# The rotary keys are multiplied ahead of the second pair's maxima

**Profile.** The page is one execution under the profiler, slowest core; times in us unless marked ns, Lnnn a source line. Parts: engine busy times, 40 slices in busy tenths (PEclk is TensorE's granted clock), DMA queues, the critical chain, the costliest instruction groups (busy, mean ns, idle before and its releaser), DMA issues.

```text
span 2696.6 us, 58756 instructions
## 1 busy us (share of the span) xinstructions
PE 2349.2 (87%) x24102; PEld 1576.8 (58%) x24102; DVE 1690.8 (63%) x3980; ACT 1139.8 (42%) x1655; POOL 913.9 (34%) x1092
## 2 busy tenths in 40 slices
PE   5767799996899589999999999999786966888999
PEld 4734577775455445555555555555454654555777
DVE  3787355453778578888888887888555556653111
ACT  3024233331233246666666665666443331333343
POOL 0236123332676254444444444444120003320000
PEclk8569899997899779999999999999897977997999
DMA  3025123222010000000000000000000010000000
GB/s 129 1 87 181 57 86 95 70 79 58 27 37 21 4 1 5 2 5 2 5 2 5 5 2 5 2 5 2 1 1 1 1 45 19 2 2 1 1 9 9
DMA packets 71527, 71.91 MB, mean 27 GB/s; under 512 B 51040, under 2 KB 64480, under 8 KB 68832
## 3 DMA queue, kind: packets, MB, share of 16 engines
q1 hardware_dynamic: 68944, 66.36, 7.5%
q10 hardware_dynamic: 2320, 1.79, 0.2%
HBM read 43.90 MB, written 24.25 MB: 25 GB/s over the span
## 4 chain that ended last, share of the span: by engine, by line
PE 48%; DVE 13%; issue 2%; ACT 1%; POOL 1%; DMA 1%; POOLq 0%; SPq 0%; DVEq 0%; PEldq 0%; another core or an unknown queue 0%; ACTq 0%
PE turned L418 8%; PE values L433 7%; DVE negM L715 6%; PE pair L412 5%; PE pair L1639 4%; PE turned L1621 4%; PE misc L485 3%; PE misc L514 1%; PE turned L588 1%; DVE negM L786 1%; PE misc L466 1%; PE misc L522 1%; PE turned L1539 1%; DVE acc L761 1%; PE turned L1351 1%
## 5 line engine op out<-in xcount | busy, mean ns | idle before, releaser
L688 ACT ACTIVATE PX<-turned 128x1024 f32<-128x1024 f32 (+1 forms) x640 | 616.3, 1002 | 567.3 <-PE turned L418 340.0
L715 DVE TENSOR_REDUCE negM<-pair 128x2 bf16<-128x512 f32 x1024 | 668.9, 693 | 167.1 <-PE pair L412 152.9
L418 PE MATMUL turned<-qs,qk 32*128 32x256 f32 x4096 | 352.0, 402 | 21.6 <-ACT PX L688 16.1
L412 PE MATMUL pair<-kf_bf,qk_bf 32*128 32x256 bf16 x2048 | 324.2, 273 | 13.2 <-DVE negM L715 5.7
L418 PEld LDWEIGHTS turned<-qs,qk 32*128 32x128 f32 x4096 | 248.4, 185 | 78.1 <-issue 65.7
L433 PE MATMUL values<-PX,values_of_heads 128*32 128x256 f32 x4096 | 274.4, 385 | 0.2 <-ACT PX L688 0.2
L906 POOL TENSOR_SCALAR qs<-mix,keep 128x256 f32<-128x256 f32 x160 | 149.1, 940 | 342.1 <-PE turned L418 314.4
L925 POOL TENSOR_TENSOR qk_bf<-mix,head_mask 128x1024 bf16<-128x1024 f32 x80 | 154.3, 1928 | 192.8 <-ACT mix L697 128.2
L412 PEld LDWEIGHTS pair<-kf_bf,qk_bf 32*128 32x128 bf16 x2048 | 132.5, 93 | 141.7 <-DVE negM L715 113.0
L908 POOL TENSOR_SCALAR qk<-mix,head_mask,setup_sum 128x256 f32<-128x256 f32 x320 | 173.7, 551 | 0.0
L433 PEld LDWEIGHTS values<-PX,values_of_heads 128*32 128x32 f32 x4096 | 106.9, 109 | 94.0 <-issue 43.1
(11 more groups left out here) (472 smaller groups left out, 4335.6 us busy)
## 6 DMA issues: line engine op xcount, KB each, us to landing
values_of_heads<-relay_on SPq DMA_DIRECT2D x16, 576.0 KB, 4.2
relay_mixed<-mix SPq DMA_DIRECT2D x8, 640.0 KB, 3.0
PX<-relay_mixed SPq DMA_DIRECT2D x8, 640.0 KB, 4.3
relay_on<-late SPq DMA_DIRECT2D x4, 1152.0 KB, 5.2
relay_on<-mix SPq DMA_DIRECT2D x4, 1152.0 KB, 5.2
relay_v<-V64s SPq DMA_DIRECT2D x4, 1040.0 KB, 5.4
relay_v<-late SPq DMA_DIRECT2D x4, 1040.0 KB, 5.4
V64s<-relay_v SPq DMA_DIRECT2D x4, 1040.0 KB, 7.3
```

What stands on the lines that cost most here:

```text
L412: mm = pe.matmul(PAIR[:, r % 2, t * S:(t + 1) * S], qm_bf[v % 2][strip(r), ORDER[k], t * P:(t + 1) * P], kf_bf[v % 2][strip(r), :], start= ...
L418: mm = pe.matmul(bank[r][:, t * S:(t + 1) * S], km[u % 2][strip(r), ORDER[k], t * P:(t + 1) * P], qs[u % 2][strip(r), k // 2, :], start=t ...
L688: act.activation(PX[:, slot:slot + 2, 0:cols], ST[half][:, :, 0:cols], ACT.Exp, scale=8 ** -0.5).then_inc(done["ex_exped"], 1)
L715: dve.tensor_reduce(negM[:, k // 2, :, 32 * r + SHIFT_ROW[ORDER[k]]], PAIR[:, r % 2, :].rearrange("p (t s) -> p t s", t=NT), X_AXIS, ALU.m ...
```

**Timings so far.**

| | us |
|---|---|
| median of 3 runs | 2700.61 |
| lowest, highest | 2696.01, 2705.03 |
| the profiled execution: its time | 2698.37 |
| its span | 2696.6 |
| busy in the span: TensorE | 2349.2 (87%) |
| VectorE | 1690.8 (63%) |
| ScalarE | 1139.8 (42%) |
| GpSimd | 913.9 (34%) |

**Reference program.**

```python
h = layernorm(x, ln1_g, ln1_b)
qkv = (h @ Wqkv).reshape(Bb, Tt, H, 3 * hd)
q, k, v = (qkv[..., :hd], qkv[..., hd:2 * hd], qkv[..., 2 * hd:])
...
def rope(t):
    t1, t2 = (t[..., :half], t[..., half:])
    return jnp.concatenate([t1 * cos - t2 * sin, t1 * sin + t2 * cos], -1)
q, k = (rope(q), rope(k))
scores = jnp.einsum('bqhd,bkhd->bhqk', q, k) / math.sqrt(hd)
causal = jnp.tril(jnp.ones((Tt, Tt), dtype=bool))
scores = jnp.where(causal, scores, jnp.asarray(-1000000000.0, scores.dtype))
probs = jax.nn.softmax(scores, axis=-1)
attn = jnp.einsum('bhqk,bkhd->bqhd', probs, v).reshape(Bb, Tt, d) @ Wproj
x = x + attn
```

**Patch.** The rotary arithmetic of VectorE becomes a function `rope(k)`. The queries' stays behind both pairs of maxima of step 0. The keys' moves, in step 1, from behind the second pair's maxima to in front of them. TensorE's two waits in rotary units change their semaphore: the keys' projection no longer waits for the queries' sum (`rope_ready`) but for the two products that read `misc` (`rope_step`), and the transposes of the output likewise wait for the keys' products and no longer for their sum (`ex_qk_taken`). The arithmetic is unchanged.

```diff
--- before.py
+++ after.py
@@ -608,7 +608,7 @@
                         mm = pe.transpose(MISC[:, :].bitcast(BF16)[:, t * P:(t + 1) * P], negM[:, 1, t, :], ident_bf[:, :])
                     mm.then_inc(done["ex_max_turned"], 1)
                 if n2 and k == 1 and A.turned:
-                    pe.wait_ge(done["rope_ready"], u + 3)
+                    pe.wait_ge(done["rope_step"], 4 * (u + 2) + 2)
                     for a, (weight, data) in enumerate(A.qk(u + 2)[2:4]):
                         mm = pe.matmul(MISC[:, a * S:(a + 1) * S], weight, data, start=True, stop=True)
                     mm.then_inc(done["ex_qk_projected"], 1)
@@ -638,7 +638,9 @@
                     pe.wait_ge(done["ex_o_copied"], 2 * u)
                     if own:
                         pe.wait_ge(done["ex_shift_ready"], 2 * u + 2)
-                    if n2:
+                    if n2 and A.turned:
+                        pe.wait_ge(done["rope_step"], 4 * (u + 2) + 4)
+                    elif n2:
                         pe.wait_ge(done["ex_qk_taken"], u + 3)
                     if u >= 2:
                         pe.wait_ge(done["ex_added"], u - 1)
@@ -821,6 +823,22 @@
                     else:
                         dve.tensor_tensor(Vn, V, A.v_bias.rearrange("p (h d) -> p h d", d=8).unsqueeze(1).broadcast_to([P, NT, 16, 8]), ALU.add)\
                             .then_inc(done["ex_v_taken"], 1)
+
+            def rope(k):
+
+                if k == 0:
+                    dve.wait_ge(done["ex_q_projected"], u + 3)
+                    if some(u + 2):
+                        dve.wait_ge(done["ex_masked"], u + 2)
+                else:
+                    dve.wait_ge(done["ex_qk_projected"], u + 3)
+                n = 4 * (u + 2) + 2 * k
+                if some(n):
+                    dve.wait_ge(done["rope_ready" if k else "ex_qk_taken"], u + 2 + k)
+                dve.tensor_tensor(pr[:, 0, :], MISC[:, 0:S], c("cos"), ALU.mult).then_inc(done["rope_step"], 1)
+                dve.tensor_tensor(pr[:, 1, :], MISC[:, S:2 * S], c("sin"), ALU.mult).then_inc(done["rope_step"], 1)
+                dve.wait_ge(done["rope_step"], n + 2)
+                dve.tensor_tensor(F[:, k, :], pr[:, 0, :], pr[:, 1, :], ALU.add).then_inc(done["ex_qk_taken" if k else "rope_ready"], 1)
 
             for k in range(4):
                 if k == 0:
@@ -855,22 +873,12 @@
                     for h in (2, 3):
                         dve.tensor_tensor(PG[k % 2][:, h, :], PX[:, k % 2 * 4 + h, :], A.gp(u), ALU.mult)\
                             .then_inc(done["ex_weighted_dve"], 1)
+                if n2 and k == 1 and A.turned:
+                    rope(1)
                 if nx:
                     max_pair(k, 1)
-                if n2 and k in (0, 1) and A.turned:
-                    if k == 0:
-                        dve.wait_ge(done["ex_q_projected"], u + 3)
-                        if some(u + 2):
-                            dve.wait_ge(done["ex_masked"], u + 2)
-                    else:
-                        dve.wait_ge(done["ex_qk_projected"], u + 3)
-                    n = 4 * (u + 2) + 2 * k
-                    if some(n):
-                        dve.wait_ge(done["rope_ready" if k else "ex_qk_taken"], u + 2 + k)
-                    dve.tensor_tensor(pr[:, 0, :], MISC[:, 0:S], c("cos"), ALU.mult).then_inc(done["rope_step"], 1)
-                    dve.tensor_tensor(pr[:, 1, :], MISC[:, S:2 * S], c("sin"), ALU.mult).then_inc(done["rope_step"], 1)
-                    dve.wait_ge(done["rope_step"], n + 2)
-                    dve.tensor_tensor(F[:, k, :], pr[:, 0, :], pr[:, 1, :], ALU.add).then_inc(done["ex_qk_taken" if k else "rope_ready"], 1)
+                if n2 and k == 0 and A.turned:
+                    rope(0)
                 if nx and k == 1 and A.gp is not None:
                     dve.wait_ge(done["maskT_loaded"], 16 * (u + 2))
                     dve.tensor_scalar(negT[(u + 1) % 2], maskT_i, 1.0, -NEG_MASK * 8 ** 0.5, ALU.subtract, ALU.mult).then_inc(done["negT_ready"], 1)
```

**After the run.** Change in run time: -0.6%.

The changed kernel takes 2687.68 us (median of 6 runs, 2681.09 to 2693.14). The kernel before, measured again beside it, takes 2702.93 us (6 runs, 2696.01 to 2705.91). The ratio is 0.994, 95% interval 0.9927 to 0.9954. That is 0.006 x 2702.93 = 16.2 us less, or 12 to 20 us by the interval; the two medians are 15.2 us apart. Its profiled execution took 2689.62 us, with a span of 2687.8.

What follows compares the result with a forecast made beforehand. TensorE was taken to bound the rotary units, its gaps set by VectorE's maxima, products and sum in a row. Removing 12.2 us of gaps and perhaps 1 us in the first units takes 2700.61 to 2687 us, range 2679 to 2695.

Steps and rivals of the forecast that it cites:

- five gaps of TensorE: Rotary units, before the output's transposes: TensorE idles 12.2 us together; the change should remove all of it.
- the first units: First, half-empty units of the pipeline: the change may give another 1 us there.
- the clock: TensorE's granted clock: fewer gaps may mean fewer 20 us stretches at 0.74, each costing about 5 us of work.
- TensorE sets the pace: Rotary units, about 2242 to 2390 us: TensorE is busy 18.45 of 20 us at full clock.
- let the products begin as soon as the keys' projection ended: VectorE, rotary units: products start at about 2315.0, end about 2315.75, before TensorE runs out of work at 2315.93.
- the delayed maxima would cost nothing: VectorE's second-pair maxima end some 0.4 us later, at about 2317.4, still before the next scores near 2318.1 to 2318.6.
- its strongest way to a slower kernel: Denser work or chance puts three more stretches at 0.74, costing 16 us against 12.2 gained: about 2704 us.

**Why the prediction was right, and the term it left out.**

The prediction was 2687 us, 2679 to 2695, and the time is 2687.68. It summed 12.2 us from five gaps of TensorE and 1 us from the first units; the clock stood beside the sum as a possible addition. That the two times are within 1 us is partly luck. The gain came out 2 to 3 us larger than the 13.2 of the sum, and the kernel before, taken as 2700.61 us, was 2.3 us slower when measured again beside the changed one.

**What bounds the rotary units.** These are the pipeline's units, one for each batch entry, that make the rotary form of queries and keys; full units also score and finish other entries. The prediction said that TensorE sets the pace there and has one long gap in each of five units, in front of the transposes of the output, while VectorE makes the second pair's maxima, the two rotary products and their sum in a row. This holds. TensorE waited there 2.44 us in the mean. With the change the gap is gone, and a unit at full clock takes 19.04 us instead of 21.47.

**Which half of the change does it.** The prediction let the products begin as soon as the keys' projection ended and be through before TensorE runs out of work. They were, at 2304.88 against 2305.05 us in the trace. The order is the main part. With VectorE's new order alone, and TensorE waiting for the sums as before, gaps of 0.54 us were left and the stretch from the start of the first full unit to the last addition into x1 went from 144.2 to 127.4 us. With TensorE's new waits alone, 1.98 of 2.44 us were left, and 139.4 us for the stretch. Together they give 125.1.

**What comes back.** It expected that the delayed maxima would cost nothing. They end 0.60 us before the next pair of scores can start, and the unit is shorter by the whole gap, so nothing came back. TensorE still waits 0.4 to 0.6 us in each unit for the maxima of the next step's first pair, as it did in the kernel before where the clock was 1.00.

**The first units.** The 1 us expected there is not seen. From the clearing of the maxima's buffer to the first of the full units the trace has 49.1 us before and 51.0 after. The granted clock differs there, though (0.99 in the six microseconds from 2242 before, in which the first products start, and 0.63 in the six from 2248 after, in which they start there). A kernel with matmuls put into the five gaps, which has the same instructions in the first units as the kernel before, needed 51.7. At best 0.7 us were gained, and single traces do not settle so small a difference.

**The clock.** This is the term that the sum left out, and it was mis-sized at zero: in the traces it is 6.6 us. The kernel before lost that much in three of its units, which took 22.3, 23.5 and 25.2 us where 21.5 is the time at 2.4 GHz. The prediction knew the granted clock of 0.74 in one stretch of 20 us and its price of about 5 us, but named chance beside cause, and its strongest way to a slower kernel had denser work lower the clock. Here the opposite was seen. Twelve matmuls put into the old gap, with everything else left as it was, held the clock at 1.00 through all units and made the kernel 0.3% faster. A gap of 3.08 us put back into the changed kernel, by letting the transposes wait for GpSimd's copy of the keys, let the clock fall in every unit and cost 1.8 us a unit beyond its own length; that kernel took 1.0017 of the time before. In one trace each, gaps of 0.54 us let it fall nowhere, and gaps of 1.98 us in some units.

The main cause of the measured gain (16.2 us by the ratio, 12 to 20 by its interval) is then TensorE's gap behind VectorE's maxima, paid twice in the kernel before: 12.2 us as idle time and 6.6 us as slower work after it. These 18.8 us are nearly the 19.1 by which the stretch of the five units shrank in the two traces; the first units ran 1.9 us longer, which leaves 17.2 us for the stage. The spans differ by less, 8.8 us, because the changed kernel's profiled execution reached the stage 8.7 us later. That part has the same code in all six kernels and began the stage at 2240.8 to 2255.1 us in their traces, so single executions can't be subtracted there.

The page "TensorE: Matmul & The Clock Gate" of the Trainium skill says, in Part 1 under "What's actually happening", that "the default state is throttled, and activity releases the throttle". The traces agree in direction: 1.00 in these units with the gap filled or closed, and 0.74 to 0.91 in part of the windows with gaps of 2.0 and 2.4 us, though others of those windows stayed at 1.00. Its section "HAM oscillation — how this bites in real kernels" tells of a matmul loop in which every tile starts slow since it comes out of a wait. The changed kernel with its transposes waiting for GpSimd shows the same pattern, with transposes of 1.08 instead of 0.63 us behind each gap.

Where the clock fell is seen in one trace of each kernel. For the other executions the mean granted clock of the whole program is on record. It is 0.915 over 27 executions of the kernel before, 0.919 over ten with matmuls in the gaps and 0.9195 over six of the changed kernel. TensorE's clock has two levels, 1.2 and 2.4 GHz, so the time at the lower one is twice (1 - mean clock) times the span. With the gaps filled that comes to some 22 us less than before (standard error about 5), and the trace of the kernel before has 21 us of it in the windows at 0.91, 0.83 and 0.74. So the falls were not peculiar to that trace. For the new order alone it stays open: its six executions have 0.916, with a standard error of 0.0015, which separates it neither from 0.915 nor from 0.919. The ratio of the times does not decide it either. Idle time alone would give 12.2 / 2702.93, a ratio of 0.9955, at the very edge of the interval, and 17.2 us gives 0.9936, inside it.

**What to carry to other kernels.**

Where a shared PSUM bank holds up TensorE, put the few instructions that read the bank ahead of independent work in the reader's queue, and raise the semaphore with the last read, not with what is made of it. Check from the timeline how long the displaced work may wait: here VectorE's maxima had 0.60 us left. Price a repeated gap of TensorE at more than its length when the granted clock is below 1.00 in windows that hold it, and compare the times of whole units, not of whole programs. As the Trainium skill's page "Perfetto Trace Analysis" advises under "Optimization Strategy", one finds the gaps on the engine that matters and then the semaphore that ends them; here that was one row, five waits of TensorE's transposes for VectorE's sum, 12.2 us together.

**What the runs showed of the hardware.**

- Matmuls whose results nobody reads made a kernel faster. With 60 more of them, twelve in each gap, the time fell to 0.997 of before. In the traces the granted clock stayed at 1.00 where it had fallen to 0.74 to 0.91.
- The clock answered to small differences in the length of a gap that comes once a unit. In one trace each, no unit was stretched with 0.54 us, some with 1.98 us (20.9 to 22.5 us a unit), three of the four timed with 2.44 us (22.3 to 25.2 us), and every unit with 3.08 us (23.95 us).
- TensorE's transposes began 0.26 us behind the end of the sum they waited for in the kernel before, and 0.05 us behind it when matmuls stood in the gap. Idleness just before does not account for it. With the new order alone TensorE was idle for 0.56 us and began after 0.25 us; with the matmuls it was idle for 0.95 us and began after 0.05 us. Why was not tried.
